# A spectral-attention, local-attention and quantised feed-forward stack: values kept per head, constants of norms in the moments, padded one-row products, smaller pieces and another order

### What is the reference?

```python
# x: (16,128,128), ctx: (16,77,128); fp32
# 1. delays from spectra: corr = mean over heads of the circular correlation of q and k
w, delay = top_k(corr_mean, 9); x = x + (sum_k softmax(w)_k * roll(v, delay_k)) @ Wo + bo
# 2. on layernorm(x), two layers of
def _layer(x, ...):                              # 8 heads of 64
    q, k, v = split(shift_token(x) @ wqkv)
    q, k = rotary_xpos(l2norm(q) * qs, l2norm(k) * ksc)
    x = x + local_attention(q, k, v) @ wo
    h = (h - mu) / sqrt(var + 1e-5) * lg + lb    # of h = shift_token(x)
    a, g = split(h @ w1 + b1); return x + (a * gelu(g)) @ w2 + b2
# 3. cross attention both ways between layernorm(x) and ctx, mixed by a sigmoid gate
# 4. on layernorm(x): y = act_quant(y) @ ternary(w1); depthwise conv of 3 taps + bias; silu;
#    act_quant @ ternary(w2)
```

### What was edited?

The values stay per head (`pv`, 512 columns for all eight heads, once for each layer and batch); each pair of heads then goes to the upper and the lower half of the array's output (`oT`), and a product with `wo` follows. The step `vo` is gone. Even heads come first in `wv` and `wo`. The delays' Hankel matrix, its DMAs and `vprime` are replaced by spectra: the struck-out exponentials are turned (`wt`), multiplied by an even and an odd table (`coef`), scale the inverse transform (VectorE), and meet the spectra of the values (`vhat`). The constant 1e-5 of a norm comes from an additional set in the moments; `b1` and `w1g` are gone, gain and bias are applied where `hT` is copied. One-row operands are padded with zeros to 128 rows; the convolution's bias is a sum of three bf16 rows. The sum of the rotated halves of q is made by accumulating transposes on TensorE; that of k is made on GpSimd or VectorE. The tap products go in twelve pieces of 128 columns, seven on VectorE, five on GpSimd. The weights' softmax is normalised in pairs of heads, and the silu stage works in halves of 256 columns. The loads are issued in another order and split. The 58 `warm` steps become 20.

```diff
 ORDER = """
-    sst warm.0 ldh warm.1 warm.2 sxn ldt tables sb sct stx spk spq warm.3 wvo sco warm.4 warm.5 warm.6 warm.7 sdw b1
-    warm.8 warm.9 small warm.10 ldq vprime warm.11 warm.12 warm.13 agg.0 mask.0.0 warm.14 ...
+    warm.0 warm.1 warm.2 warm.3 gelu.1 sst warm.4 warm.5 stx sct sb sxn spk spq wvo sco vhat wt small coef warm.6 warm.7
+    agg.0 norm.0 agg.1 warm.8 tables norm.1 warm.9 mask.0.0 ldr ss.0.0.1 yT.0.0 pk.0.0 pq.0.0 ...
...
-    1.0 warm.43 s1.0 s2.0 ...  ffn.1 warm.52 warm.53 warm.54 warm.55 warm.56 warm.57
+    hqT.0.0 warm.18 hq.0.0 am.1.0 am.1.1 hq.1.0 hq.1.1 warm.19 hqT.1.0 hqT.1.1 ffn.0 ffn.1
...
 # TensorE
-            def values_to_output(l, g):
-                for a in range(HALF):
-                    last = pe.matmul(banks.of("vo", l, g)[:, a * 128:a * 128 + 128], wvT[rows, l, a, :], wo[rows, l, a, :], start=True,
-                                     stop=True)
-            def values(l, b, g):
-                pe.matmul(banks.of("pv", l, b, g)[:, :], yT[:, b, :], head_wvo[:, l, g, :], start=True, stop=True)
+            def values(l, b):
+                pe.matmul(banks.of("pv", l, b)[:, :], yT[:, b, :], wv[:, l, :], start=True, stop=True)
+            def outputs_turned(l, b, s):
+                for q in range(2):
+                    for n in range(2):
+                        last = pe.matmul(banks.of("oT", l, b, s)[DH * n:DH * n + DH, q * 128:q * 128 + 128], v[:, b, s, 2 * q + n, :],
+                                         probT[:, b, s, 2 * q + n, :], start=True, stop=True)
             def weighted(l, b):
                 for s in range(2):
-                    for a in range(HALF):
-                        last = pe.matmul(banks.of("wo", l, b)[:, 0:128], probT[:, b, s, a, :], vx[:, b, s, a, :],
+                    for q in range(2):
+                        last = pe.matmul(banks.of("wo", l, b)[:, 0:128], out_turned[:, b, s, q, :], wo[:, l, 2 * s + q, :],
...
+                        for t in (t_cos, t_sin):
+                            for a in range(4):
+                                last = pe.matmul(banks.of(*unit)[:, a * 128:a * 128 + 128], t[:, b, 0, a * 128:a * 128 + 128], ident,
+                                                 start=(t is t_cos and a == 0), stop=(t is t_sin), is_transpose=True,
+                                                 skip_group_check=True)
...
-            def hidden_bias():
-                for l in range(LAYERS):
-                    for part in range(2):
-                        for j in range(3):
-                            last = pe.matmul(banks.of("b1")[0:HT[j], n:n + 1], w1g[:, l, at:at + HT[j]], lngb[:, 1, l:l + 1], ...)
...
             def correlated(b):
-                pe.wait_ge(hank_loaded, 16 * NB)
-                pe.matmul(banks.of("agg", b)[:, 0:128], hank[:, b, :], vprime[:, b, :], start=True, stop=True)
+                pe.matmul(u, ones[:, :], bo_row, start=True, stop=False)
+                pe.wait_ge(*turned_ready.after(b))
+                pe.matmul(u, turned_dft[:, b, 0, :], vhat[:, 0, b, :], start=False, stop=False)
+                pe.matmul(u, turned_dft[:, b, 1, :], vhat[:, 1, b, :], start=False, stop=True)
...
-                pe.matmul(banks.of("h", b)[:, :], ones[0:1, :], conv_row[:, :], start=True, stop=False, ...)
+                pe.matmul(banks.of("h", b, x)[:, 0:256], ones_b[:, :], conv_parts[:, 256 * x:256 * x + 256], ...)
 # GpSimd
-                pool.tensor_tensor(tap_w[:, k, :], q1[:, :], tap_w[:, k, :], ALU.mult)
+                pool.tensor_tensor(tap_w[:, k, piece], q1[:, piece], tap_w[:, k, piece], ALU.mult)
+            def rotated_sum(l, b, part):
+                for x in range(2):
+                    last = pool.tensor_tensor(t_cos[:, b, part, piece], t_cos[:, b, part, piece], t_sin[:, b, part, piece], ALU.add)
 # VectorE
-                return dve.tensor_scalar(vareps[:, a:b], meanvar[:, a:b, 1], LN_EPS, None, ALU.add)
+            dve.memset(stats[:, :, 8:9], LN_EPS * D)
 # ScalarE
-                act.activation(hT[:, b, :], banks.of("hT", l, b)[:, 0:128], ACT.Copy)
+                act.activation(hT[:, b, :], banks.of("hT", l, b)[:, 0:128], ACT.Identity, bias=lngb[:, 1, l:l + 1],
+                               scale=lngb[:, 0, l:l + 1])
```

More of the change, by code:

```diff
@@ L45, in fourier, with delay_parts @@
     return np.concatenate([cosines, sines], axis=1)
+def delay_parts():
+    t = np.arange(T, dtype=np.float64)
+    turns = 2 * np.pi * np.outer(t, np.arange(T // 2 + 1)) / T
+    cosines, sines = np.cos(turns), np.sin(turns)
+    inner = slice(1, T // 2)
+    even = np.concatenate([cosines, cosines[:, inner]], axis=1)
+    odd = np.concatenate([sines, -sines[:, inner]], axis=1)
+    odd[:, [0, T // 2]] = 0.0
+    return even, odd
 def constant_array():
@@ L59, in constant_array @@
     cols["inverse_dft"] = (dft * weight[None, :] / T / D).T
+    even, odd = delay_parts()
+    cols["even_part"], cols["odd_part"] = D * even, D * odd
+    cols["zero"] = np.zeros((128, 1))
+    cols["ident"] = np.eye(128)
     half = np.arange(0, DH, 2, dtype=np.float64)
@@ new lines @@
+    pv.0.0 nm.0.0.1 qs scores.0.1 ks pT.0.0.0 sm.0.1.0 sm.0.1.1 pT.0.0.1 oT.0.0.0 nm.0.1.0 oT.0.0.1 nm.0.1.1 wo.0.0
+    pT.0.1.0 hs.0.0 hm.0.0 pT.0.1.1 xn.0.0 oT.0.1.0 qw oT.0.1.1 hT.0.0 parts wo.0.1 gu.0.0.1 gu.0.0.0 hm.0.1 gu.0.0.2
+    hs.0.1 vr xn.0.1 yT.1.0 rounding kw hb.0.0 hT.0.1 ss.1.0.1 pk.1.0 add.1.0.1 kn.1.0 gu.0.1.2 gu.0.1.0 gu.0.1.1
+    rot.1.0.1 ss.1.0.0 pq.1.0 yT.1.1 exp.1 mask.1.0 rot.1.0.0 pq.1.1 pk.1.1 rot.1.1.0 ss.1.1.1 kn.1.1 tq.1.0 tk.1.0
+    tq.1.1 scores.1.0 pv.1.1 rot.1.1.1 add.1.1.1 sm.1.0.1 sm.1.0.0 taps vg tap.1.0 tk.1.1 nm.1.0.1 mask.1.1 pv.1.0
@@ L196 @@
+    mix.1 dT.0 hb.0.1 c127.1 quant.1 warm.17 h.0.1 h.0.0 dT.1 hq.0.1 h.1.0 am.0.0 h.1.1 silu hqT.0.1 am.0.1 hqT.0.0
+    warm.18 hq.0.0 am.1.0 am.1.1 hq.1.0 hq.1.1 warm.19 hqT.1.0 hqT.1.1 ffn.0 ffn.1
 """
@@ L219, in keys_of, with in_pairs @@
     return [step[1:] for step in told(*wanted)]
+def in_pairs(keys):
+    return [(*key, p) for key in keys for p in range(2)]
 def batches_of(c):
     return range(*CHUNKS[c])
-FILLS = ("sct stx sco wvo b1 vprime agg rounding warm yT pT vo pv wo hs hT gu down vg ks qs kw qw vs zT vc s1 s2 p1T a "
+FILLS = ("sct stx wvo vhat wt coef agg rounding warm yT pT pv oT wo hs hT gu down vg ks qs kw qw vs zT vc s1 s2 p1T a "
          "dT hqT ffn").split()
@@ L238, in psum_units @@
         return [("spk",), ("spq",)]
+    if name == "sco":
+        return [("sco",), ("sce",)]
     if name == "hb":
@@ L253, in emptied_by @@
         return unit
+    if step[0] == "hs":
+        return ("xn", *unit[1:])
     return ("sm", *unit[1:]) if step[0] == "mask" else step
@@ L501, in xattn_ffn_stack_kernel @@
         shift_ready = sem("correlation_shift_ready")
-        exp_ready = sem("delay_exponentials_ready")
         delay_ready = sem("delay_weights_ready")
+        turned_ready = Signal(sem("turned_transform_ready"), [(b,) for b in range(NB)])
         var_ready = Signal(sem("variance_ready"), told("agg", "hm", "z_moments", "mix"))
@@ L584, in _ @@
             sp.dma_start(x0[:, :, :], x.rearrange("b t d -> t b d")).then_inc(x_loaded, 16)
[L585 to L586 removed]
+            sp.dma_start(weight("corr_w")[:, 0:256], packed("corr_w")[:, 0:256]).then_inc(kq_loaded, 16)
+            sp.wait_ge(rows_cleared, 1)
+            sp.dma_start(corr_rows[0:1, :, :].rearrange("p a n -> p (a n)"), rows_in[:, 0:512]).then_inc(corr_rows_loaded, 16)
+            sp.dma_start(weight_span("corr_w", "cb")[:, 256:], packed("corr_w", "cb")[:, 256:]).then_inc(corr_loaded, 16)
             sp.dma_start(ctxT[:, :, :], ctxT_in).then_inc(ctxT_loaded, 16)
[L588 to L592 removed]
+            sp.wait_ge(rows_cleared, 2)
+            sp.dma_start(bo_row[0:1, :], row("bo")).then_inc(bo_loaded, 16)
+            load("wqk0", "wqk0", first_loaded)
+            load("wv", "wo", values_loaded)
+            sp.dma_start(q1[:, :], packed("q1")).then_inc(q_loaded, 16)
+            sp.dma_start(q2[:, :], packed("q2")).then_inc(q_loaded, 16)
+            sp.wait_ge(pool_set, 1)
+            for n in range(3):
+                sp.dma_start(conv_rows[32 * n:32 * n + 1, :], row("conv_b")).then_inc(conv_loaded, 16)
+            sp.dma_start(cross_rows[:, :, :].rearrange("p a n -> p (a n)"), row("bv", "bg")).then_inc(cross_rows_loaded, 16)
+            sp.dma_start(tap_w[:, :, :].rearrange("p k o -> p (k o)"), row("taps")[0].partition_broadcast(128)).then_inc(
+                taps_loaded, 16)
+            load("w1", "w1", w1_loaded)
+            load("wqk1", "cw", rest_loaded)
+            work = {"ldr": value_rows_in, "ffn": store}
             for name, *args in schedule():
@@ new lines, in rotated_sum, with normalised_keys @@
+            def rotated_sum(l, b, part):
+                pool.wait_ge(*banks.taken("qk"[part], l, b))
+                for x in range(2):
+                    piece = slice(256 * x, 256 * x + 256)
```

(64 more changed lines are left out.)

698 lines of the change are left out of this document (363 added, 335 removed).

### What does the profiler show before the change?

One profiled execution on the slowest core, in us unless ns is written; L12 is line 12 of the kernel. 1 busy time (PEld: TensorE's weight loads), 2 busy tenths in 40 slices (PEclk: granted clock), 3 DMA queues, 4 the chain that ended last, 5 costly groups with the idle time before them and its releaser, 6 DMA issues.

```text
span 126.0 us, 2069 instructions; the slowest of 8 cores (120.3 to 126.0 us)
## 1 busy us (share of the span) xinstructions
PE 117.5 (93%) x672; PEld 77.2 (61%) x672; DVE 79.9 (63%) x259; ACT 57.1 (45%) x164; POOL 33.3 (26%) x46
## 2 busy tenths in 40 slices
PE   6879399999999999899999999999998999998948
PEld 2376169554465666698785447857956778662433
DVE  0401880439998984995538999999337664877241
ACT  1210010001455779982753355899327376252140
POOL 4200000002295833001106894124218210110000
PEclk9999955589999999999999999999999999999999
DMA  3699603599400000000000000000000000000000
GB/s 68 103 342 290 224 0 43 136 296 350 207 0 0 0 0 8 0 0 0 0 0 5 0 0 0 3 5 0 0 0 3 0 5 0 0 0 0 0 20 27
DMA packets 2649, 6.72 MB, mean 53 GB/s; under 512 B 278, under 2 KB 1485, under 8 KB 2383
## 3 DMA queue, kind: packets, MB, share of 16 engines
q1 hardware_dynamic: 1954, 5.82, 14.8%
q10 hardware_dynamic: 685, 0.77, 3.3%
HBM read 6.38 MB, written 0.13 MB: 52 GB/s over the span
## 4 chain that ended last, share of the span: by engine, by line
PE 73%; DMA 8%; DVE 6%; ACT 5%; issue 4%; POOL 1%; ACTq 1%; DVEq 0%; POOLq 0%
PE bank L1243 10%; PE bank L1244 9%; DMA scales<-rows_in 8%; PE bank L1367 6%; PE bank L1438 4%; PE bank L1428 4%; PE bank L1331 3%; PE bank L1420 3%; PE bank L1462 3%; PE bank L1380 3%; PE bank L1411 3%; ACT prob L1096 3%; PE bank L1401 3%; PE bank L1471 2%; PE bank L1628 2%
## 5 line engine op out<-in xcount | busy, mean ns | idle before, releaser
L1243 PE MATMUL bank<-zeros 128*128 128x512 bf16 x58 | 24.5, 423 | 1.0 <-DVE zeros L1041 1.0
L1244 PE MATMUL bank<-zeros 128*128 128x512 bf16 x58 | 24.5, 422 | 0.0
L621 POOL TENSOR_TENSOR rstd<-vareps,minus_half 128x1 f32<-128x1 f32 x10 | 5.7, 572 | 53.8 <-DVE vareps L680 53.8
L1096 ACT ACTIVATE prob<-bank,nmax,rnorm 128x128 f32<-128x128 f32 x32 | 14.2, 470 | 0.6 <-DVE nmax L861 0.5
L627 POOL TENSOR_TENSOR rnorm<-ssqc,minus_half 128x8 f32<-128x8 f32 x8 | 13.1, 1642 | 3.4 <-DVE ssqc L835 3.1
L1243 PEld LDWEIGHTS bank<-zeros 128*128 128x128 bf16 x58 | 6.4, 110 | 7.4 <-issue 4.0
L1244 PEld LDWEIGHTS bank<-zeros 128*128 128x128 bf16 x58 | 6.1, 106 | 5.5 <-issue 3.0
L1066 ACT ACTIVATE yT<-bank 64x128 f32<-64x128 f32 x4 | 1.1, 270 | 17.4 <-PE bank L1348 14.4
L1367 PE MATMUL bank<-late_weights,yT 128*128 128x512 f32 x16 | 8.2, 615 | 0.1
L1428 PE MATMUL bank<-head_wvo,yT 128*128 128x512 f32 x16 | 8.1, 606 | 0.0
L1438 PE MATMUL bank<-vx,probT 128*128 128x128 f32 x64 | 8.0, 279 | 0.0
(11 more groups left out here) (250 smaller groups left out, 243.0 us busy)
## 6 DMA issues: line engine op xcount, KB each, us to landing
late_weights<-weights_in SPq DMA_DIRECT2D x1, 1536.0 KB, 12.1
late_weights<-weights_in SPq DMA_DIRECT2D x1, 1024.0 KB, 8.2
tap_w<-rows_in SPq DMA_DIRECT2D x1, 768.0 KB
w1g<-weights_in SPq DMA_DIRECT2D x1, 682.0 KB, 10.7
late_weights<-weights_in SPq DMA_DIRECT2D x1, 512.0 KB, 9.4
q<-weights_in SPq DMA_DIRECT2D x2, 256.0 KB, 5.7
cst<-constants_in ACTq DMA_DIRECT2D x1, 320.0 KB, 7.3
early_weights<-weights_in SPq DMA_DIRECT2D x1, 268.0 KB, 6.9
```

The source lines that it names most:

```text
L621: pool.tensor_tensor(rstd[:, a:b], vareps[:, a:b], minus_half[:, 0:b - a], ALU.pow).then_inc(rstd_ready.sem, 1)
L1096: last = act.activation(prob[:, b, s, h, :], banks.of("sim", l, b, s)[:, h * 128:h * 128 + 128], ACT.Exp, bias=nmax[:, b, n:n + 1], scale= ...
L1243: pe.matmul(u[:, :], zeros[:, :], zeros[:, :].unsqueeze(1).to_broadcast([128, 4, 128]), start=True, stop=True).then_inc(*banks.fills("warm ...
L1244: pe.matmul(u[:, :], zeros[:, :], zeros[:, :].unsqueeze(1).to_broadcast([128, 4, 128]), start=True, stop=True).then_inc(*banks.frees("warm ...
```

### How fast was the old version?

| | before |
|---|---|
| runs, us | 125.43, 127.23, 129.24 |
| span of the profiled execution, slowest core (core 2), us | 126.0 |
| spans of the 8 cores, us | 120.3 to 126.0 |
| busy share PE, DVE, ACT, POOL | 93%, 63%, 45%, 26% |
| instructions | 2069 |

### Faster or slower?

The kernel now needs 15.5% less time.

| | before | after |
|---|---|---|
| median of the runs, us (4 runs each) | 127.05 | 106.21 |
| lowest and highest, us | 125.43, 129.24 | 105.75, 107.22 |
| ratio, with its 95% interval | | 0.8445 [0.8365, 0.8524] |
| profiled execution, us | | 105.75 |
| its span, slowest core, us | 126.0 | 103.9 |

A forecast was written before the change was run, and what follows sets the result against it. The prediction took TensorE's queue as full where the change acts, though much of that was fillers; 127.2 - 8 (front) - 8 (layers) - 2 (end) + 1 (GpSimd's sums) = 110.2 us, given as 110.5, range 102 to 119.

The forecast's parts named there:

- In the layers TensorE's queue is full, so fillers, the wv-wo products and half of the value products release 8 us.: Layers: TensorE busy 64.4 of 65.4 us; fillers release 10, wv-wo products 4.6, value products 4.0, about 4 returns; 8 taken.
- Neither engine can be packed fully; VectorE stays near 49 us.: Layers: TensorE's work falls near 51 us, VectorE's stays near 49; alternating steps prevent full packing, so 8 us is taken.
- GpSimd's slower sums give 1 us back.: Sums on GpSimd: being slower there, they add 1 us to the forecast time.
- In the front the scales' DMA and the one-column bias products are what the chain waits for, 8 us.: Front: chain waits 9.64 us for scales, then 4.35 us of bias products; moving tables and cutting steps saves 8 us.
- With two thirds of the fillers gone the clock falls in the layers, 130 us.: Layers, strongest way to end slower: 40 us at half clock add some 20, giving 130 us; chance of slower 0.06.
- The end: 2 us.: End, a serial path: bf16 one-row products, shorter quantising steps and a halved silu stage save 2 us.

### Why the time fell by 16%, and why the forecast's range held while its reasons did not

The forecast was 110.5 us, 102 to 119; measured were 106.2 us against 127.05, a ratio of 0.8445 [0.8365, 0.8524]. The direction and the range were right. Its terms for the layers and the end had the right size by the slowest core (8 against 8.3, 2 against 2.4), but the causes given for front and layers were wrong, so that the sum came out near is in good part luck. The front's term of 8 us met 11.4 on the slowest core and 6.5 on one that kept its clock.

**The main cause.** In the two layers (70.1 to 61.8 us) it is the new step order together with the new instructions and their division between engines. Neither does it alone, as transferred. All four pairings were run, and the layers took:

| layers, us | old instructions | new instructions |
|---|---|---|
| old order | 70.1 (69.2 with 19 of 23 fillers out, clock kept) | 82.3 to 84.8; 80.4 to 81.4 with all the old fillers |
| new order | 78.7 to 83.0 | 61.7 to 61.8 |

Each half-change costs 8.6 us or more, part of it in a lower clock (0.86 to 0.98 in the mixed pairings), and both together save 8.3. The reading is that the order says what each engine does next, so it fits the durations and the owners that it was made for; which waits carry the loss was not shown. Where a step had no counterpart in the other order I chose its place, so the two mixed pairings are what a plain transfer gives, not the best that could be made of them. Whether the old instructions with an order made anew for them would come near 62 us, so that the order alone is the gain, was not tried. The forecast gave the order no term. In the front (26.5 to 20.0 us on a core that kept its clock) the largest part measured is the way of the delays' weights through two DMAs.

**"In the layers TensorE's queue is full, so fillers, the wv-wo products and half of the value products release 8 us."** The size was right (8.3), the step failed. It took a busy share for a bound. Its working was off as well: it let 23 fillers go where 4 stay, its terms add to 49.8 us of work where it says 51, and its layers of 65.4 us leave out the last 4.7 of 70.1. TensorE's busy time fell by 11.6 us (69.1 to 57.5), not by 13. TensorE was marked busy for 69.1 of the layers' 70.1 us, but taking 19 fillers (8.2 us) out of the kernel before left it at 126.6 us, ratio 0.9987 [0.989, 1.0083]: waits for other engines, hidden behind the fillers, came to light, and TensorE idled for 6.0 us where it had idled for 1.0. The Trainium skill ("Perfetto Trace Analysis", Identifying the Most-Contended Engine) says that TensorE's matmul busy share is no good measure of how close a kernel is to its limit; the trace agrees that it misleads, here because fillers count as busy: 99% busy, and nothing gained by taking 8.2 us away. Taking real products away too, by values per head, made that kernel longer still (137.1 us), with idle time and a lower clock in the layers.

**"Neither engine can be packed fully; VectorE stays near 49 us."** VectorE's work in the layers fell by 1.2 us (53.9 to 52.7), not by the forecast 2, but it was packed better: 85% of the layers instead of 77%. It is near the bound in the changed layers: with six sums of rotated halves put back on it (3.5 us) and 1.6 us taken off TensorE, the changed kernel took 110.3 us, and its layers 3.0 us more on a core at full clock. TensorE's queue is near the bound too: 8.2 us of fillers put into the changed layers cost 5.1 us. The forecast counted the sums that leave VectorE in passing, and as four where they are six; they are one of the things that matter.

**"GpSimd's slower sums give 1 us back."** Wrong in sign for the whole division of the sums: it gains about 4 us of the kernel (110.3 against 106.2, measured apart; the ratios to the kernel before are 0.8741 [0.8685, 0.8797] and 0.8445 [0.8365, 0.8524]). TensorE's accumulated transposes of q and GpSimd's sums of k are in that number together; which carries more was not tried.

**"In the front the scales' DMA and the one-column bias products are what the chain waits for, 8 us."** The step failed. With the tables moved and the bias products gone the kernel before took 126.4 us, ratio 0.9887 [0.975, 1.0023]. The chain named them because they came last before their engines went on. The delays' weights were then ready 1.0 us earlier, but behind them stood a later end, the two DMAs that spread these weights, issued at 15.8 and used by a product at 21.24. With these gone too (the weighting left out) that product started at 17.6 and the time was 121.3 us, ratio 0.9595 [0.9471, 0.9718], 3.7 us less by the two ratios. That run also issued the loads that had stood behind these DMAs in SyncE's list 12 us earlier or more, so the number isn't the DMAs' own alone; the 3.6 us by which the product starts earlier are the part read directly. The forecast had the DMAs among what goes and gave them no price. The change replaces them with a turn, three small products and four scalings on chip, 2.6 us from the struck-out weights to the first aggregation product.

For the slowest core the forecast's reading was nearer. Its 24 bias products took 4.35 us, against 2.29 on a core at full clock, and from the issue of the two DMAs at 18.7 to the product that uses them at 27.3 TensorE had no idle time: there fillers and bias products at half clock, and not the DMAs, filled the wait.

The rest of the front is not settled by runs. Two sums over the quantised weights, 1.2 us on VectorE between the first aggregation (22.6 us on core 5) and the normalised tokens (25.0), have moved into the layers. The changed kernel starts with twice as many fillers, and TensorE comes to its higher level at 7 instead of 13 us; that this is worth some 2 us is an estimate from the delay search, whose correlations start at 10.4 instead of 13.2 us on the cores compared, the move of the tables included.

Of the front's 11.4 us 4.9 are what the slowest core lost against one that kept its clock; it was granted 0.53 of it from 16 to 27 us. In the profiled execution of the changed kernel every core's front stood at 1.00, and the 8 spans lie within 0.6 us, where they lay within 5.7. Since the slowest core is what counts, that steadiness is part of the gain.

**"With two thirds of the fillers gone the clock falls in the layers, 130 us."** It did not in the changed kernel (1.00 in the layers on all cores). It was a real danger all the same: with as few fillers in the layers and the old instructions the clock was 0.57 for 8 us on one core, and with the new instructions in the old order 0.86 to 0.90 over the layers. The reading, not tested by itself, is that in the changed kernel the work leaves few gaps: TensorE idles for 4.3 us of its layers, against 18.4 in the old order.

**"The end: 2 us."** 24.5 to 22.1 us on the slowest core, 2.4. No run took its parts asunder.

### What carries over to other kernels?

A queue that fillers keep full tells nothing of its bound: take the fillers' time out of the busy time first, and look at which waits stand beside them on the other engines. A chain of waits names the last of several; before an item on it is priced, look for the second latest, above all a DMA. And where engines walk a fixed list, a change of the work and a change of the list are one change: price them together, and don't expect half of it to bring half the gain.

### What did the runs show of the hardware?

**The level of TensorE at the start isn't in the granted-clock row.** That row says 1.00 (9 in the page's tenths) from the first slice, but in both kernels the early fillers start 0.43 us apart and later ones 0.22, a level of 1.2 and then of 2.4 GHz for 512 columns. TensorE's timeline of the changed kernel (start, length):

```profile
5.23 0.63 PE L1376 MATMUL bank<-zeros 128*128 128x512 bf16 x1
5.66 0.63 PE L1377 MATMUL bank<-zeros 128*128 128x512 bf16 x1
...
15.13 0.38 PE L1376 MATMUL bank<-zeros 128*128 128x512 bf16 x1
15.35 0.38 PE L1377 MATMUL bank<-zeros 128*128 128x512 bf16 x1
```

There TensorE worked without a gap from 0.99 us and its products got short at about 7. In the kernel before (core 5) it had a gap of 1.25 us before 6.98 and one-row products ahead of it, and they got short at about 13.

**Products in the array's two halves run at the same time, but don't take half the time.** In the same timeline the halves of one pair start 0.01 us apart:

```profile
12.59 0.32 PE L1455 MATMUL bank<-wvo,spec_t 128*64 128x128 f32 x1
12.60 0.32 PE L1457 MATMUL bank<-wvo,spec_t 128*64 128x128 f32 x1
```

The sixteen records of one layer's and batch's head outputs take 1.18 us on the chain (eight in 0.59, twice), where the sixteen full-width ones before took 1.82: a factor of 1.5. The Trainium skill ("TensorEngine Tiling (Array Packing)", Theoretical Speedup) gives up to 2 for a small dimension of 64 or less; no run here comes to it.

**A pair of DMAs of 38.5 KB took over 5 us although the DMA engines had been idle.** They spread the delays' weights from one partition over 77, and from their issue to the use of the matrix it took 5.3 us (kernel before, core 5, issued at 16.8) and 5.4 us (tables moved, core 4). Windows of core 5; the last two numbers are the DMA share and GB/s:

```profile
16.00:17.00 1.00, 1.00 (x12) 1.00 (x11) 0.67 (x3) 0.00 (x0) 0.00 (x0) 1.00 0.00 0
17.00:18.00 1.00, 1.00 (x10) 0.76 (x10) 0.31 (x5) 0.00 (x0) 0.00 (x0) 1.00 0.00 0
18.00:19.00 1.00, 1.00 (x7) 0.58 (x6) 1.00 (x11) 0.00 (x0) 0.00 (x0) 1.00 0.25 23
19.00:20.00 1.00, 1.00 (x8) 0.63 (x7) 0.45 (x2) 0.00 (x0) 0.00 (x0) 1.00 0.69 109
```

From 16 to 18 nothing moved, and then little; two loads of 256 KB issued behind them, at 17.8 and 18.4, are in these numbers. When the pair landed isn't in the trace. The 64 KB stores at the end of the changed kernel took 1.6 us from issue to landing. What makes the difference was not tried.
